# Expert stage of a hybrid block: 32 groups of 256 slots and seven of 128 in place of 39 of 256, with another order of work in the small ones

## What was changed

The last seven groups have 128 slots (`UNIT`) and the first 32 have 256. The groups of 256 are planned from whole multiples of 256 slots of each expert (rounded up for the last expert), capped at 32; a second plan, `plan_halves`, of some 30 small VectorE operations on 8 to 56 columns a partition, covers what is left in units of 128. It is issued behind the first plan and ahead of the first group's weight splits. In the small groups each operation on rows, hidden values and outputs acts on 128 slots, and the weights are split as before. In them ScalarE and VectorE take the gelu chunks first and the next group's up weights between them. The up matmuls of every group wait for each half of the split weights where they first read it. Some tables move to other places of the on-chip memory.

```diff
-GROUPS = (TOK * PICKS - E) // GS + E
+UNIT = GS // 2
+UNITS = (TOK * PICKS - E) // UNIT + E
+FULL = TOK * PICKS // GS
+HALVES = UNITS - 2 * FULL
+GROUPS = FULL + HALVES
+assert HALVES >= E - 1
...
+        def is_half(g):
+
+            return isinstance(g, int) and g >= FULL
+
+        def parts_of(g):
+
+            return 1 if is_half(g) else 2
+
+        def added_before(g):
+
+            return FULL * 32 + (g - FULL) * 16 if is_half(g) else g * 32
+
+        def planned(eng, g):
+
+            if isinstance(g, int) and g == FULL:
+                eng.wait_ge(halves_ready, 1)
...
         def load_group(eng, g):
+            n = parts_of(g)
             at_row = eng.value_load(table[0:1, 1, bass.ds(g, 1)], min_val=0, max_val=IDLE_ROW)
-            eng.dma_start(xg[:, :, :], slots_d[bass.ds(at_row, GS)].rearrange("(s p) r -> p s r", p=P)).then_inc(xg_loaded, 16)
+            eng.dma_start(xg[:, 0:n, :], slots_d[bass.ds(at_row, n * P)].rearrange("(s p) r -> p s r", p=P)).then_inc(xg_loaded, 16)
...
+        def hidden_in(g, c):
+
+            return banks[c][:, :].rearrange("p (f n) -> p f n", f=2)[:, :, 0:parts_of(g) * P]
...
-            pairs = (GROUPS - 2) // 2
+            pairs = (FULL - 3) // 2
...
+                for s in range(n):
...
+            with pool.Fori(2, FULL) as g:
+                proj_lower(g)
+                add(g - 1)
+            for g in range(FULL, GROUPS):
                 proj_lower(g)
                 add(g - 1)
             add(GROUPS - 1)
...
-            def fc_upper(g, par):
+            def fc_upper(g, par, parts=range(DH)):
                 e = expert_of(g)
                 landed = act.value_load(table[0:1, 2, bass.ds(g, 1)], min_val=16, max_val=16 * E)
 
                 if not isinstance(g, int) or g > 1:
                     act.wait_ge(up_mm, g * 4 - 4)
                 act.wait_ge(ld_w, landed)
-                for a in range(DH):
+                for a in parts:
...
             def act_group(g, par):
-                if g_on(g + 1):
+                if is_half(g):
+                    proj_upper(g, 1)
+                    gelu(g, 0)
+                    outputs(g - 1)
+                    gelu(g, 1)
+                    if g_on(g + 1):
+                        fc_upper(g + 1, 1 - par, range(0, 1))
+                    gelu(g, 2)
+                    if g_on(g + 1):
+                        fc_upper(g + 1, 1 - par, range(1, DH))
+                    gelu(g, 3)
+                else:
                     fc_upper(g + 1, 1 - par)
-                gelu(g, 0)
-                proj_upper(g, 1)
-                gelu(g, 1)
-                if g_on(g - 1):
-                    outputs(g - 1)
-                gelu(g, 2)
-                gelu(g, 3)
+                    gelu(g, 0)
+                    proj_upper(g, 1)
+                    gelu(g, 1)
+                    if g_on(g - 1):
+                        outputs(g - 1)
+                    gelu(g, 2)
+                    gelu(g, 3)
                 if g_on(g + 1):
                     x_upper(g + 1)
                 if g_on(g + 2):
 
+                    planned(act, g + 2)
                     act.wait_ge(meta_read, g * 2 + 4)
                     act.sem_inc(act_passed, 1)
                     load_group(act, g + 2)
...
+            half_steps = [0]
+
+            def half(ins):
+                half_steps[0] += 1
+                ins.then_inc(half_step, 1)
+                dve.wait_ge(half_step, half_steps[0])
+
+            units, twice, left, half_ends = (half_units[:, n] for n in range(4))
+
+            def plan_halves():
+
+                half(v.tensor_scalar(units, n_slots, 1.0 / UNIT, 63.5 / UNIT, ALU.mult, ALU.add))
+                half(v.tensor_scalar(units, units, MAGIC, None, ALU.add))
+                half(v.tensor_scalar(units, units, MAGIC, None, ALU.subtract))
+                half(v.tensor_scalar(twice[:, 0:1], ends[:, 0:1], 2.0, None, ALU.mult))
+                half(v.tensor_tensor(twice[:, 1:E], ends[:, 1:E], ends[:, 0:E - 1], ALU.subtract))
...
+                half(v.tensor_scalar(landed, expert, 16.0, 16.0, ALU.mult, ALU.add))
+                v.tensor_copy(table[:, 2, FULL:GROUPS], landed).then_inc(halves_ready, 1)
...
             def dve_group(g, par):
-                if g_on(g + 1):
+                if is_half(g):
+                    hidden(g, 0)
+                    hidden(g, 1)
+                    if g_on(g + 1):
+                        e = expert_of(g + 1)
+                        fc_lower(g + 1, 1 - par, e, range(0, 1))
+                        slot_meta(g + 1)
+                    hidden(g, 2)
+                    hidden(g, 3)
+                    if g_on(g + 1):
+                        x_lower(g + 1)
+                        fc_lower(g + 1, 1 - par, e, range(1, DH))
+                else:
+                    planned(dve, g + 1)
                     fc_lower(g + 1, 1 - par, expert_of(g + 1))
-                hidden(g, 0)
-                hidden(g, 1)
-                if g_on(g + 1):
+                    hidden(g, 0)
+                    hidden(g, 1)
                     slot_meta(g + 1)
-                hidden(g, 2)
-                hidden(g, 3)
-                if g_on(g + 1):
+                    hidden(g, 2)
+                    hidden(g, 3)
                     x_lower(g + 1)
+
+            plan_halves()
 
             after_attention(dve)
...
             def up(g, par):
                 pe.wait_ge(x_lo_ready, g + 1)
-                pe.wait_ge(fc_lo_ready, g * 2 + 2)
...
-                            ins = mm(banks[c][:, (f % 2) * GS:(f % 2 + 1) * GS], w[:, hh, f * P:(f + 1) * P], m[:, hh, :],
+                            if f == 0 and w is fc_hi[par] and n < DH:
+                                pe.wait_ge(fc_hi_ready, g * 2 + hh + 1)
+                            if f == 0 and w is fc_lo[par]:
+                                pe.wait_ge(fc_lo_ready, g * 2 + hh + 1)
+                            ins = mm(hidden_in(g, c)[:, f % 2, :], w[:, hh, f * P:(f + 1) * P], m[:, hh, 0:parts_of(g) * P],
                                      start=(n == 0), stop=(n == 5))
...
-                    for s, bank in enumerate((psP, psO)):
+                    for s, bank in enumerate((psP, psO)[:parts_of(g)]):
```

More of the change, by code:

```diff
@@ L106, in constants @@
     counting = np.stack([np.triu(np.ones((P, P)), 1), np.ones((P, P))], axis=1)
-    numbers = np.broadcast_to(np.arange(GROUPS)[None, :, None], (P, GROUPS, E))
+    numbers = np.broadcast_to(np.arange(FULL)[None, :, None], (P, FULL, E))
     return {
@@ L130, in hybrid_block @@
         EXPERT = (DH * DFF + FC * D) * 4
+        ALWAYS_BYTES = 4416
+        Z_BYTES = NG * B * HT * 4
         SENT_BYTES = 36064
@@ L134, in hybrid_block @@
         AREAS = {
-            "always": (0, 2560),
-            "ffn": (2560, weights_at),
+            "always": (0, ALWAYS_BYTES),
+            "ffn": (ALWAYS_BYTES, weights_at),
+            "plan": (ALWAYS_BYTES + Z_BYTES, ALWAYS_BYTES + 2 * Z_BYTES),
             "weights": (weights_at, end),
-            "attention": (2560, weights_at + LATE * EXPERT - SENT_BYTES),
+            "attention": (ALWAYS_BYTES, weights_at + LATE * EXPERT - SENT_BYTES),
             "sent": (weights_at + LATE * EXPERT - SENT_BYTES, weights_at + LATE * EXPERT),
@@ L260, in hybrid_block @@
         behind_f = at("behind_f", [P, LATE - 1])
-        counts = at("counts", [P, 4, E])
+        counts = place("always", "counts", [P, 5, E])
         tail_f = at("tail_f", [P, E])
         tail = place("always", "tail", [P, E], I32)
[L264 to L267, removed]
+        numbers = place("always", "numbers", [P, FULL, E])
+        past = place("plan", "past", [P, FULL, E])
+        past_end = place("plan", "past_end", [P, FULL, E])
+        plan = place("plan", "plan", [P, 4, FULL])
+        half_units = place("always", "half_units", [P, 4, E])
+        half_past = place("always", "half_past", [P, 3, HALVES, E])
+        half_plan = place("always", "half_plan", [P, 5, HALVES])
         w_ffn = place("weights", "w_ffn", [P, E, DH * DFF + FC * D])
@@ L322, in hybrid_block @@
         rows_ready = sem("rows_ready")
+        half_step, halves_ready = sem("half_step"), sem("halves_ready")
         counts_mm, plan_step, plan_ready, filled_up, idle_stored = (
@@ L461, in _ @@
                 weights_in(sp, E - LATE + n)
-            sp.wait_ge(y_added, 32 * GROUPS)
+            sp.wait_ge(y_added, added_before(GROUPS))
         @block.gpsimd
@@ L554, in add @@
             def add(g):
+                n = parts_of(g)
                 if later(g):
-                    pool.wait_ge(y_added, g * 32)
+                    pool.wait_ge(y_added, added_before(g))
                 pool.wait_ge(meta_read, g * 2 + 2)
                 gate()
-                nc.gpsimd.tensor_copy(add_id[:, :], slot_id[:, bass.ds(g, 1), :]).then_inc(id_ready, 1)
+                nc.gpsimd.tensor_copy(add_id[:, 0:n], slot_id[:, bass.ds(g, 1), 0:n]).then_inc(id_ready, 1)
```

(108 more changed lines are left out.)

## The computation

```python
def _L1_ffn_ref(x, router_w, w_fc, w_proj):
    E, K = (8, 2)
    b, s, d = x.shape                      # d = 256, w_fc 256 x 1024, w_proj 1024 x 256
    flat_x = x.reshape(b * s, d)
    router_logits = flat_x @ router_w
    router_probs = jax.nn.softmax(router_logits, axis=-1)
    topk_w, topk_idx = jax.lax.top_k(router_probs, K)
    topk_w = topk_w / jnp.sum(topk_w, axis=-1, keepdims=True)
    combine = jnp.sum(jax.nn.one_hot(topk_idx, E, dtype=flat_x.dtype) * topk_w[..., None], axis=1)
    out = jnp.zeros_like(flat_x)
    for e in range(E):
        h = jax.nn.gelu(flat_x @ w_fc[e], approximate=False)
        out = out + combine[:, e:e + 1] * (h @ w_proj[e])
    return out.reshape(b, s, d)
```

## The kernel as it stood

| | before |
|---|---|
| median of 3 runs | 728.85 us (727.73 to 730.87) |
| the profiled execution's own time | 726.27 us |
| span of that execution in the trace | 724.5 us |
| busy PE, PEld, DVE, ACT, POOL | 647.4, 624.2, 516.5, 413.7, 429.6 us |
| span from 300 to 700 us, PE busy | 400 of 400 us |

### Its profile

One profiled execution on the slowest core, in us unless ns is written; L12 is line 12 of the kernel. 1 busy time (PEld: TensorE's weight loads), 2 busy tenths in 40 slices (PEclk: granted clock), 3 DMA queues, 4 the chain that ended last, 5 costly groups with the idle time before them and its releaser, 6 DMA issues. The chain is left out here.

```text
span 724.5 us, 16522 instructions
## 1 busy us (share of the span) xinstructions
PE 647.4 (89%) x5010; PEld 624.2 (86%) x5010; DVE 516.5 (71%) x1217; ACT 413.7 (57%) x703; POOL 429.6 (59%) x340
## 2 busy tenths in 40 slices
PE   0496999999940699999999999999999999999993
PEld 0385888888840599999999999999999999999993
DVE  8764577777764577787878777877787777777761
ACT  1804777766520556566666656565656565756550
POOL 5002326777666256766666666767676767676763
PEclk9999999999975799999999999999999999999998
DMA  8805752222323454433131313222222222232312
GB/s 343 273 0 186 276 179 74 92 90 97 106 105 113 136 162 146 96 108 59 29 59 31 57 31 57 41 47 45 43 49 39 51 37 52 36 53 35 57 19 29
DMA packets 39486, 64.13 MB, mean 89 GB/s; under 512 B 3808, under 2 KB 34848, under 8 KB 38304
## 3 DMA queue, kind: packets, MB, share of 16 engines
q0 software_dynamic: 14304, 18.92, 14.7%
q1 hardware_dynamic: 14816, 34.55, 13.5%
q10 hardware_dynamic: 10336, 10.31, 5.6%
HBM read 37.96 MB, written 25.81 MB: 88 GB/s over the span
## 5 line engine op out<-in xcount | busy, mean ns | idle before, releaser
L574 POOL TENSOR_TENSOR pj_lo<-w_ffn,pj_hi 128x1024 fp32r<-128x1024 f32 x78 | 189.1, 2425 | 122.8 <-ACT pj_hi L615 106.3
L1167 DVE TENSOR_TENSOR fc_lo<-w_ffn,fc_hi 128x1024 fp32r<-128x1024 f32 x78 | 116.1, 1527 | 86.2 <-ACT fc_hi L615 86.2
L564 POOL DMA_INDIRECT out<-y,add_id x78 | 121.9, 1563 | 45.1 <-issue 43.7
L615 ACT ACTIVATE pj_hi<-w_ffn 128x1024 fp32r x78 | 82.7, 1060 | 94.9 <-PE psO L1464 89.3
L615 ACT ACTIVATE fc_hi<-w_ffn 128x1024 fp32r x78 | 78.3, 1051 | 43.4 <-issue 43.4
L1464 PE MATMUL psP<-pj_hi,h_hi 128*128 128x256 f32 x312 | 91.5, 293 | 0.2 <-DVE h_lo L1167 0.2
L1464 PE MATMUL psP<-pj_hi,h_lo 128*128 128x256 f32 x312 | 88.5, 284 | 0.0
L1464 PE MATMUL psO<-pj_hi,h_lo 128*128 128x256 f32 x312 | 88.3, 283 | 0.0
L1464 PE MATMUL psO<-pj_lo,h_hi 128*128 128x256 f32 x312 | 88.3, 283 | 0.0
L1464 PE MATMUL psP<-pj_lo,h_hi 128*128 128x256 f32 x312 | 88.3, 283 | 0.0
L1464 PE MATMUL psO<-pj_hi,h_hi 128*128 128x256 f32 x312 | 88.1, 282 | 0.0
(11 more groups left out here) (252 smaller groups left out, 1639.4 us busy)
## 6 DMA issues: line engine op xcount, KB each, us to landing
w_ffn<-in_w_ffn SPq DMA_DIRECT2D x8, 2048.0 KB, 8.2
xg<-slots ACTq DMA_DIRECT2D x38, 265.0 KB
xc<-in_x_ch SPq DMA_DIRECT2D x4, 1024.0 KB, 8.9
out<-x SPq DMA_DIRECT2D x16, 256.0 KB
x<-in_x_tok SPq DMA_DIRECT2D x1, 3072.0 KB, 25.2
slots<-fill SPq DMA_DIRECT2D x9, 265.0 KB, 2.8
out<-y,add_id POOLq DMA_INDIRECT x78, 3.9
w_in<-in_w_in SPq DMA_DIRECT2D x1, 1024.0 KB, 13.7
```

The source lines that it names most:

```text
L564: nc.gpsimd.indirect_dma_start(out_d, bass.IndirectOffsetOnAxis(ap=add_id[:, s:s + 1], axis=0), y[:, s, :], None, compute_op=ALU.add).then ...
L574: nc.gpsimd.tensor_tensor(pj_lo[:, 4 * a:4 * a + 4, :], w_ffn[:, bass.ds(e, 1), (2 + a) * DFF:(3 + a) * DFF].rearrange("p a (c d) -> p (a ...
L615: nc.scalar.activation(out, src, ACT.Copy, **kw).then_inc(done, 1)
L1167: v.tensor_tensor(out, whole, upper.bitcast(F32), ALU.subtract).then_inc(done, 1)
```

## Timing with the edit

Faster: a run takes 2.4% less time than it did.

| | before | after |
|---|---|---|
| median | 728.29 us (4 runs, 727.46 to 730.87) | 711.15 us (4 runs, 710.61 to 712.42) |
| ratio to before, 95% interval | | 0.9761 (0.9732 to 0.9791) |
| the profiled execution's own time, its span | 726.27, 724.5 us | 710.64, 708.5 us |
| busy PE, PEld, DVE, ACT, POOL | 647.4, 624.2, 516.5, 413.7, 429.6 us | 625.1, 600.6, 499.5, 404.4, 420.6 us |
| first up, first down, last down matmul starts | 242.01, 251.94, 711.91 us | 249.53, 257.80, 697.68 us |

The kernel is 17.1 us faster. In the two profiles the first down matmul comes 5.9 us later, the way from it to the last one is 20.1 us shorter, and what follows the last matmul 1.8 us shorter: 5.9 - 20.1 - 1.8 = -16.0 us, the difference of the spans. Of the 5.9 us, 1.8 are there before the new plan begins: the last step of the old one starts at 238.02 us after the change and at 236.25 us before it.

A forecast was written before the change was run, and what follows sets the result against it. It took TensorE's instruction count to bound the expert stage, with GpSimd's 7.4 us near in small groups. The sum was 728.9 - 24 - 2 + 10 = 713 us, set at 715 for doubt, range 704 to 745.

The forecast's parts named there:

- the shorter end: After the last matmul: one scattered add of the last group, with its issue, goes, saving about 2 us.
- TensorE never pauses in the full groups and its instruction count sets the end: Expert stage: TensorE busy 100.00 us of 100, instructions 0.119 us apart, so 39 groups at about 11.9 us set the end.
- the nearest bound: GpSimd in a small group: two splits of 2.43 us, a scattered add of 1.56, about 1 us copy and issue: 7.4 us.
- a small group takes 8.5 us and seven save 24 us: Last seven groups: 74 instructions, at most 8.8 us; taken as 8.5 us with some waiting, saving 7 x 3.4 = 24 us.
- the small groups' plan delays the start by 10 us: Ahead of the first weight split: some 30 VectorE steps, 6 to 21 us, taken as 12, about 2 hidden in a wait.
- the 2 us put on for doubt: Whole kernel: the sum of 713 us was raised to 715 for doubt about the matmuls.
- rounded operands lose their single pass at 128 columns: Small groups' 48 up matmuls: 0.23 us each, 14 us a group, about 751 us; slower by over 0.5% had chance 0.30.
- the new order of VectorE's and ScalarE's work only keeps the small groups near their bound: Small groups: the new order, with the finer waits of up matmuls, only keeps them near GpSimd's bound; no size given.

## Review

### Why the prediction was right in its main mechanism and off in two of its terms

The main cause of the gain is the number of TensorE's instructions in the last seven groups. A group of 128 slots has 74 in place of 100, 24 of the 26 that went being down matmuls, and takes 9.26 us where one of 256 slots takes 11.93: 18.7 us for seven. With the 24 down matmuls put back, the small group took 11.30 us and the kernel 725.4 us (one run). The measured terms are -18.7 for the groups, -1.8 for the shorter end (2 were forecast) and +3.3 for the plan ahead of the first matmul, together -17.2 against a measured -17.1 us. That they meet to 0.1 us is chance, since the plan's price alone is known to 1.2 us either way.

That TensorE never pauses in the full groups and its instruction count sets the end: right, and in the small groups nearly so, 8.4 of their 9.26 us being its instructions. With GpSimd's splits in the small groups cut to a quarter of their columns, the group's period stayed at 9.26 us, so the splits, which the prediction took for the nearest bound, did not set it.

That a small group takes 8.5 us and seven save 24 us: too good by 5 us. The prediction took up matmuls of half the columns to be partly cheaper and allowed little for waits. They are hardly cheaper: 0.112 us at 128 columns, 0.120 at 256 and 0.112 at 64, where only the columns were changed. With 256 columns again in the small groups the kernel took 711.7 us, against 711.2. Each matmul here has a weight load of 128 columns of its own, and the trace shows one record of it for every matmul. The Trainium skill, TensorE: Matmul & The Clock Gate, LDWEIGHTS (loading the stationary operand), gives such a load about its columns / 1.2 in ns, which by that rule is 107 ns as an estimate. The spacing of 0.112 us agrees with it, but no run here loads fewer weights, so that the load is the floor is likely and not shown. Where the clock stood at half in the kernel with the plan in later groups, matmuls of 128 and of 256 columns both ran 0.21 us apart. The other part is 0.8 us of waits: 0.6 for the third hidden chunk, behind VectorE's up split, and 0.2 for the low up weights.

That the small groups' plan delays the start by 10 us: too dear by a factor of three, and this is the step that failed. The prediction read two kinds of steps, 0.2 and 0.7 us apart, as a matter of width and took the middle. After the change 8-column steps are 0.7 us apart at 226 us and 0.20 from 238 us on; what slows the earlier ones is open. The whole plan took 6.1 us, and added alone to the kernel before it cost 3.3 us (2.1 to 4.5), since part of it falls into a wait of 1.6 us of TensorE for the next group's rows. That the two errors, 5 us and 7 us, have opposite signs and nearly cancel is luck; with the 2 us put on for doubt the forecast of 715 us was 4 us too slow.

The rival, that rounded operands lose their single pass at 128 columns and the kernel takes 751 us: it did not happen; each of these products is one instruction, 74 in a small group with the transposes.

That the new order of VectorE's and ScalarE's work only keeps the small groups near their bound, a step without a term in the sum: too little. With the order of the full groups in the small ones the kernel took 719.1 us, so half of the gain hangs on it. In the worst group one of VectorE's splits, 1.21 us alone, took 5.92 us and ended after both of GpSimd's, TensorE waited 4.09 us and came back at half clock. With that order and GpSimd's splits cut to a quarter of their columns, two of VectorE's splits took 2.36 us together and the kernel 707.0 us. The Trainium skill, SBUF — State Buffer, SBUF: two separate sides, says that VectorE, in an operation with two inputs from on-chip memory, and GpSimd, in one that reads that memory, take one pair of ports as an exclusive lock for a whole instruction. These durations agree with it: the added 4.7 us are the length of two of GpSimd's splits of 2.4 us.

### What to carry to other kernels

Where TensorE goes from matmul to matmul, each with its own weight load, cut the number of matmuls: fewer columns below 256 bought 7% of the spacing, one matmul less all of it. When a group of work shrinks, look at which VectorE and GpSimd operations now meet, since the collision can cost more than the smaller group saves, and behind a stall of 3 to 4 us TensorE ran some 5 us at half clock. Small VectorE steps are better placed where GpSimd is idle: 30 of them cost about 3 us at the start, and the kernel that spread them over three groups in which GpSimd works was 13 us slower than the one with them at the start. In its trace TensorE fell back by 12 us up to the end of those steps, and by 7 more in the last two groups, where two splits met and no step was left.

### What the runs showed of the hardware

- The granted clock fell under a TensorE that was busy in every record. With up matmuls of 64 columns in place of 128, at the same 0.112 us spacing and without a gap, it fell to 0.50 (1.2 GHz) again and again in the small groups, and the kernel took 723.2 (one run) in place of 711.2 us. With 128 columns it stayed at 1.00 in them.
- After a stall of TensorE of 3.27 or 4.09 us the next matmuls ran 0.21 us apart in place of 0.12, for about 5 us in the second case (653.95 to 658.8 us). After one of 2.00 us ahead of up matmuls of 128 columns they did so for 13.6 us without a gap (701.8 to 715.4), with 128 and with 256 columns alike.
- A VectorE operation on 7 columns, 0.17 us alone, lasted 2.04 and 2.91 us beside GpSimd's splits, to the end of each.
